# Zero passes through TensorE ahead of the waits of the first and the last batch

### What does this kernel compute?

```python
x = x + tanh(g_xattn[0]) * banded_attention(layernorm(x), ctx)       # window of 16, causal, 16 heads of 16
x = x + tanh(g_ffn[0])   * (shared_expert(n) + top2_of_8_experts(n)) # n = layernorm(x), silu, hidden 128
x = x + tanh(g_xattn[1]) * full_attention(layernorm(x), ctx)         # relative bias, mask, 128 keys
x = x + tanh(g_ffn[1])   * int8_matmul(layernorm(x), rhs)            # rows of x and columns of rhs quantized
```

### Which lines change?

A tile of zeros (128x512, float32) is filled by GpSimd at the start, so the semaphore that counts these fills is waited for at 14 in place of 13. `idle_passes(n)` issues n matmuls of this tile with itself into bank 7, whose result nobody reads. They stand at six places: two at the start of TensorE's program, three before the rhs transposes in step 0, two before the FFN norm's transposes and two before the logits of batch 0, three before the first weight transposes and four before the quantized transposes of the last batch.

```diff
+        zeros = sb("zeros", [P, 512])
...
+        IDLE = bank[7]
...
-            eng.wait_ge(pool_set, 13)
+            eng.wait_ge(pool_set, 14)
...
+            g.memset(zeros[:, :], 0.0).then_inc(pool_set, 1)
...
+            def idle_passes(n):
+
+                for i in range(n):
+                    t.matmul(IDLE[:, :], zeros[:, 0:P], zeros[:, :], start=True, stop=True)
+
+            def at_rest(b, first, n):
+
+                if type(b) is int and b == first:
+                    idle_passes(n)
+
+            idle_passes(2)
+
             def norm_t(b, par, N):
 
+                if N is FN:
+                    at_rest(b, 0, 2)
...
             def weights_t1(b, par, u):
 
+                if u == 0:
+                    at_rest(b, B - 1, 3)
                 upto(pe, A1.p_ready, b, 4, u + 1)
...
             def logits(b, par):
+
+                at_rest(b, 0, 2)
...
             def q_t(b, par):
 
+                at_rest(b, B - 1, 4)
                 upto(pe, qb_ready, b)
...
                 if type(s) is int and s == 0:
+                    idle_passes(3)
                     rhs_transposed()
```

More of the change, by code:

```diff
@@ L339, in later_constants @@
                 sp.dma_start(w_sb[:, 2 * ATT_W:NW], weights[:, 2 * ATT_W:NW]).then_inc(wf_in, 16)
-                sp.wait_ge(pool_set, 13)
+                sp.wait_ge(pool_set, 14)
                 sp.dma_start(b2_sb[0:NE, :], b2).then_inc(b2_in, 16)
@@ L410, in _ @@
             g.memset(A0.vb[:, :, :, :, :], 0.0).then_inc(pool_set, 1)
-            pool.wait_ge(pool_set, 8)
+            pool.wait_ge(pool_set, 9)
             for i in range(2):
```

### What does the profiler show before the change?

How to read it: one execution, slowest core, us unless ns; L and a number is a source line. 1 busy time by engine, 2 the same in 40 slices (tenths; PEclk the granted TensorE clock), 3 DMA queues, 4 the chain that set the end, 5 groups by cost and what they waited for, 6 DMA issues and landing times. The chain is left out here.

```text
span 482.5 us, 14207 instructions
## 1 busy us (share of the span) xinstructions
PE 436.1 (90%) x5240; PEld 385.8 (80%) x5240; DVE 305.8 (63%) x798; ACT 344.4 (71%) x817; POOL 319.8 (66%) x517
## 2 busy tenths in 40 slices
PE   1576999999999999999999999999999999999671
PEld 1466889898898988988888989888898889887450
DVE  2234537495857668594949587775859494958532
ACT  5244568686878778687868786887869687777575
POOL 4116367495858688686959585867869594969331
PEclk9967989999999999999999999999999999999965
DMA  7711001010201010110102020101011010100000
GB/s 264 294 27 40 14 24 29 16 37 2 53 2 51 14 39 26 31 34 27 38 2 61 0 61 0 54 7 37 24 28 32 23 38 8 42 12 2 11 2 21
DMA packets 20411, 18.43 MB, mean 38 GB/s; under 512 B 5513, under 2 KB 19474, under 8 KB 19986
## 3 DMA queue, kind: packets, MB, share of 16 engines
q1 hardware_dynamic: 20370, 17.88, 12.0%
HBM read 12.70 MB, written 2.10 MB: 31 GB/s over the span
## 5 line engine op out<-in xcount | busy, mean ns | idle before, releaser
L461 POOL TENSOR_TENSOR bm<-rel_sb,mask_neg 128x512 f32<-128x512 f32 x64 | 81.1, 1291 | 0.0
L1159 PEld LDWEIGHTS bank<-f_xt,w_sb 128*128 128x128 f32 x576 | 70.6, 201 | 6.0 <-issue 5.7
L1159 PE MATMUL bank<-f_xt,w_sb 128*128 128x128 f32 x576 | 74.1, 287 | 0.3 <-DVE a_t L794 0.3
L1164 PE MATMUL bank<-w_sb,h 128*128 128x256 f32 x288 | 67.4, 379 | 0.0
L475 POOL TENSOR_TENSOR a_t<-a_t,a_nm 128x512 f32<-128x512 f32 x64 | 65.3, 1042 | 1.1 <-DVE a_nm L819 0.8
L1164 PEld LDWEIGHTS bank<-w_sb,h 128*128 128x128 f32 x288 | 53.4, 190 | 6.6
L900 DVE SCALAR_TENSOR_TENSOR acc<-bank,cf,acc 128x256 f32<-128x256 f32 x112 | 53.9, 481 | 6.4 <-DVE acc L900 1.7
L671 ACT ACTIVATE h<-bank,col 128x128 f32<-128x128 f32 x144 | 39.8, 355 | 24.4 <-PE bank L1159 24.4
L813 DVE TENSOR_TENSOR a_t<-bank,bm 128x512 f32<-128x512 f32 x64 | 42.5, 685 | 3.3 <-PE bank L1080 3.0
L1024 PE MATMUL bank<-w_sb,a_ctx 128*128 128x256 f32 x128 | 35.0, 397 | 10.1 <-DMA w_sb<-in_weights_dram 10.1
L819 DVE TENSOR_REDUCE a_nm<-a_t 128x4 f32<-128x512 f32 x64 | 41.9, 676 | 0.0
(11 more groups left out here) (136 smaller groups left out, 1004.5 us busy)
## 6 DMA issues: line engine op xcount, KB each, us to landing
a_ctx<-in_ctxT_dram SPq DMA_DIRECT2D x32, 128.0 KB, 2.1
a_vb<-a_v SPq DMA_DIRECT2D x96, 25.5 KB, 1.9
w_sb<-in_weights_dram SPq DMA_DIRECT2D x1, 2304.0 KB, 11.3
x<-in_x_dram SPq DMA_DIRECT2D x16, 128.0 KB, 2.1
out_dram<-y SPq DMA_DIRECT2D x16, 128.0 KB, 1.9
w_sb<-in_weights_dram SPq DMA_DIRECT2D x2, 512.0 KB, 6.4
rel_sb<-in_rel_dram SPq DMA_DIRECT2D x1, 1024.0 KB, 12.3
w_sb<-in_weights_dram SPq DMA_DIRECT2D x1, 1024.0 KB, 14.3
```

The lines of the kernel that those rows point to most:

```text
L461: g.tensor_tensor(bm[:, UH * u:UH * (u + 1), :], rel_sb[:, UH * u:UH * (u + 1), :], mask_neg[:, None, :].to_broadcast([P, UH, S]), ALU.add ...
L1159: n = t.matmul(o, wslice(off, k, 0, HID, HID), FN.xt[:, k, :], start=(k == 0), stop=(k == KC - 1))
L1164: return t.matmul(home[:, half_ * D:(half_ + 1) * D], h[par][:, e, :], wslice(2 * ATT_W + W1_W, e, 0, D, D), start=first, stop=True)
```

### How long did it take before?

| what | us |
|---|---|
| median of 3 timed runs (lowest, highest) | 484.73 (481.47, 485.16) |
| the profiled execution, its time | 484.48 |
| its span | 482.5 |
| TensorE busy (matmul) | 436.1, 90% |
| VectorE, ScalarE, GpSimd busy | 305.8, 344.4, 319.8 |
| wait of TensorE before the first scores (line 1038) | 5.1 |
| wait before the FFN's transpose in batch 0 (line 999), before its logits (line 1139) | 2.0, 1.7 |
| wait before the last batch's weight transposes (line 1090) | 3.8 |
| wait before the last batch's quantized transpose (line 1187) | 6.2 |

### What was predicted before the run?

TensorE was taken to set the pace in the steady middle, with gains only at the two ends: 2 us, 1.5 us and 0.7 us, so 484.7 - 4.2 = 480.5 us, range 475.5 to 484.8.

### Did it help?

New time over old: 0.9896, so faster.

The changed kernel took 478.33 us (median of 4, 477.62 to 481.06) against 484.94 us (median of 4, 481.47 to 485.16): a ratio of 0.9896, with a 95% interval of 0.9849 to 0.9943. The ratio and its interval are estimated from the single executions and are not the quotient of the two medians, which is 0.986. By the ratio the kernel is faster by about 5 us of 480, and its time lies inside the forecast range of 475.5 to 484.8. The forecast gave 0.55 to a time within 1% and 0.42 to a gain of over 1%; a gain of 1.0%, with 0.6% to 1.5% as its interval, doesn't settle between the two. The profiled execution of the changed kernel was the slowest of its four (481.06 us, span 479.0), and that of the kernel before took 484.48 us (span 482.5), so the two traces have 3.5 us to tell of, less than the medians.

What follows compares the result with a forecast made beforehand.

Steps and rivals of the forecast that it cites:

- The FFN of batch 0 gives back 2 us.: Hidden-layer matmuls at 44.57 us: some 2 us of their 5.70 us come back at full clock, TensorE being the bound right after.
- The last batch gives 1.5 us: Tail: three passes holding the clock over the 3.79 us wait save about 3 us; 2.3 us stay empty, so half counted.
- the price of a pass: A zero pass of 512 columns was put at about 0.5 us at full clock or 1.0 us at half.
- The first batch up to 32 us gives 0.7 us.: Start of the kernel: TensorE work stays thin and is paced by other engines, so only 0.7 us is gained.
- The four passes before the last transposes are worth nothing and delay nothing.: Last wait, 6.23 us: too long for four passes (2 to 4 us), only 1 us of TensorE work follows; gain nothing.
- The steady middle is untouched.: Between the two ends TensorE sets the pace, and the change does nothing there.
- The rival: Clock drops anyway; three half-clock passes before the rhs transposes delay first scores 1.5 us: 486 us. Slower by over 1%: 0.03.

### Why was the prediction right in its outcome, and where its sum was off?

The main cause: the clock granted to TensorE no longer falls to half (from 2.4 to 1.2 GHz) where batch 0's FFN begins and where the last batch's second attention is finished, because zero passes keep the array at work in the waits before. With passes of 8 columns in place of 512, all else kept, the kernel was where it had been (ratio 1.0003, 0.9979 to 1.0027); with the full passes it took 0.9896 of the time before (0.9849 to 0.9943), and 0.9908 (0.9874 to 0.9942) when measured again. For the FFN this is shown by times and traces. For the last batch it rests on the traces: its passes alone gave 0.9986 (0.9965 to 1.0006), which is not clear of noise, and in the one trace with 8-column passes the end of the kernel was as short as with full ones.

The Trainium skill's page "TensorE: Matmul & The Clock Gate", in its section "Part 1: The HAM clock gate", says that "the default state is throttled, and activity releases the throttle". By that rule the passes should act through their work and not through their number, and the runs agree: the same number of narrow passes gained nothing.

Eight executions were profiled: one of the kernel before, two of the changed kernel, four of kernels with only a part of the passes, and one with 8-column passes in all places. The prediction's steps, one by one:

- **The FFN of batch 0 gives back 2 us.** Right. Its first 32 hidden-layer instructions take 3.8 us with full passes ahead and 5.7 to 6.4 us without. The passes there alone gave 0.9955 (0.9935 to 0.9975), which is 2.2 us. In the traces the stretch from the first scores to the last four instructions of that hidden layer is 2.5 us shorter on average with them. Behind those instructions TensorE waits 0.4 us for the gates of the experts, so nothing more is to be had from the clock there.
- **The last batch gives 1.5 us: half of 3 us, since 2.3 us of the wait would stay empty.** The direction fits the traces, in which the stretch from the last batch's second scores to the end is 1.9 us shorter on average. The step that failed is the price of a pass. So three passes fill 2.84 us of 3.8, only 1.0 us stays empty, and the clock held from there through the transposes and the weighted sums. With the passes of the last batch alone, the stretch from those transposes to the output projection went from 9.27 to 7.82 us. The 3 us were also too much: in the one trace in which the clock held over the output projection too, the last stretch was 2.4 us shorter (25.3 us, against 27.7 us without passes). In the other three with full passes the clock fell again at the output projection, whose inputs come by way of three short waits (0.50, 0.59 and 0.47 us); it took 1.71 to 2.08 us there, and 1.13 us where the clock held.
- **The first batch up to 32 us gives 0.7 us.** This gain was not seen. The passes of step 0 alone gave 1.0005 (0.9979 to 1.0031), so a gain of 1.0 us is the most that the interval allows. The first scores start at 23.7 us with those passes and at 23.6 us in the kernel before, held by VectorE, which waits for the load of the second x until 21.5 us. After that TensorE's work is thin, and at 28 to 32 us it was wholly or mostly at half clock with those passes and without. Without them the rest of the change gave 0.9927 (0.9888 to 0.9966) of the time before, which cannot be told from the full change.
- **The four passes before the last transposes are worth nothing and delay nothing.** They delayed nothing, but with a smaller margin than thought: they took 3.6 to 4.8 us of a wait of 6.2 us, and not 2 to 4. They seem to be worth a little: from the start of the last transposes to the end it is 4.80 to 4.85 us in the four traces with full passes and 5.02 to 5.10 us in the other four, since the two transposes take 0.3 us in place of 0.4, and the multiplication behind them 0.4 in place of 0.6. A kernel with these passes alone was not measured.
- **The steady middle is untouched.** No pass stands there, but the middle is not the same in every execution, which the prediction left out. In four of the eight traces the clock also falls once in the FFN of batch 1, near 70 us, which costs 1.6 us. It did so in the profiled executions of both the kernel before and the kernel after, so that these two traces, 3.5 us apart, show less than the medians. It was not seen in the traces with the FFN's or the last batch's passes alone. Whether the passes make this drop rarer isn't shown. The changed kernel's two traces both have it, and each is of the slowest execution in its set (481.06 and 481.37 us, where the others took 477.6 to 480.6).

The forecast summed the gains to 4.2 us. By stretches of the traces they are 2.5 us for the FFN and 1.9 us for the last batch, 4.4 us together. That the sums are so near is partly luck: the 0.7 us that did not come are more than made up by 0.5 us more in the FFN and 0.4 us more at the end. The medians differ by 6.6 us in the first measurement and by 4.8 us in the second (483.64 to 478.87 us). Why these two differ isn't shown; which executions had the drop near 70 us is a likely part of it. That the clock has a part in the spread is seen in 31 timed executions of the kernel before: those up to 482.1 us have a mean granted clock of 0.962 to 0.965, and those from 484.5 us on have 0.952.

The rival had two parts. The passes did not delay the first scores by 1.5 us: in step 0 they ended at 19.9 us at the latest, and the rhs transposes behind them at 20.8 us, before VectorE was free at 22.5 us. The other part, that the clock drops all the same behind the passes, came true only at the last output projection, in three of the four traces.

### What carries over to other kernels?

Where TensorE waits some microseconds ahead of a dense stretch that is on the critical path, filling the wait with work on unused data can bring that stretch to full clock, as it did in batch 0's FFN (3.8 us in place of 5.7 or more); look for a group of matmuls that takes twice its usual time behind a wait. It paid where TensorE is the bound behind the wait, as in that FFN, and nothing was seen where a load sets the next start, as in step 0. Price one pass by a row of the same type and count its instructions first, so that the passes fill the wait and don't outlast it.

### What did the runs show of the hardware?

```profile
13.10 2.05 PE L1014 MATMUL bank<-a_xt,w_sb 128*128 128x128 f32 x8 [0.56 <-ACT a_xt L579]
```

```profile
11.94 1.13 PE L1031 MATMUL bank<-a_xt,w_sb 128*128 128x128 f32 x8 [0.57 <-ACT a_xt L582]
```

- The instant at which the clock falls isn't set by the program alone. The same last output projection took 1.13, 1.71, 1.76 and 2.08 us in four executions of kernels with the same three passes before it and the same four behind it. The Trainium skill's page "TensorE: Matmul & The Clock Gate", in its section "Part 1: The HAM clock gate", says of the rise to full speed that its instant differs from run to run; these four show the same of a fall. With the drop near 70 us, worth 1.6 us and there in four of eight traces only, this makes one trace too little to tell a gain of 0.3%.
- Multiplying zeros counts as work: 512-column passes whose operands are all zero held the clock at 1.00 in every trace that had them, over batch 0's hidden layer (44 to 48 us) or over the last batch's transposes and weighted sums (458 to 464 us). In every trace without them, or with 8 columns, windows of 2 us in these stretches show 0.50.
